# Differential attention with an fp8 FFN: normalisation and first projections by pairs of blocks, a shorter warm-up, and another order of the ending

**Profiler page.** One profiled execution on the slowest core, in us unless ns is written; L12 is line 12 of the kernel. 1 busy time (PEld: TensorE's weight loads), 2 busy tenths in 40 slices (PEclk: granted clock), 3 DMA queues, 4 the chain that ended last, 5 costly groups with the idle time before them and its releaser, 6 DMA issues.

```text
span 197.5 us, 3554 instructions
## 1 busy us (share of the span) xinstructions
PE 182.2 (92%) x1446; PEld 78.3 (40%) x1450; DVE 92.4 (47%) x218; ACT 163.6 (83%) x136; POOL 59.4 (30%) x71
## 2 busy tenths in 40 slices
PE   6899989899999999999989999999998999899940
PEld 6855334454332323242333424344342423233830
DVE  0975798431223240540472025216703697895840
ACT  2156865899999999999999999999999899998010
POOL 8526600042216142314442043235216124320000
PEclk9999999999999999999999999999999999999997
DMA  5967377780000000000277781000000000000051
GB/s 174 404 242 245 73 179 205 207 190 10 0 0 3 0 0 3 0 0 3 60 203 188 181 191 39 0 3 0 0 3 0 0 3 0 0 3 0 0 178 44
DMA packets 8149, 14.99 MB, mean 76 GB/s; under 512 B 1984, under 2 KB 5312, under 8 KB 8128
## 3 DMA queue, kind: packets, MB, share of 16 engines
q1 hardware_dynamic: 7440, 14.05, 25.5%
q10 hardware_dynamic: 688, 0.66, 1.0%
HBM read 5.26 MB, written 1.05 MB: 32 GB/s over the span
## 4 chain that ended last, share of the span: by engine, by line
PE 74%; ACT 15%; DVE 4%; POOL 1%; issue 1%; POOLq 0%; DVEq 0%
PE ps L910 29%; PE ps L898 17%; ACT probs L442 13%; PE ps L752 8%; PE ps L758 4%; PE ps L941 4%; PE ps L747 3%; PE ps L851 3%; PE ps L813 3%; DVE area L529 2%; DVE o_t L594 1%; ACT probs L430 1%; PE ps L742 1%; PE ps L947 1%; ACT L430 1%
## 5 line engine op out<-in xcount | busy, mean ns | idle before, releaser
L442 ACT ACTIVATE probs<-ps,shift 128x1536 f32<-128x1536 f32 x96 | 140.1, 1554 | 2.4 <-PE ps L898 1.6
L910 PE MATMUL ps<-probs,v_all 128*32 128x512 f32 (+3 forms) x768 | 78.1, 496 | 1.5 <-DVE o_t L594 1.5
L366 POOL TENSOR_SCALAR_AFFINE_SELECT probs<-probs 128x1024 f32<-128x1024 f32 (+1 forms) x40 | 36.7, 917 | 109.7 <-ACT probs L442 109.6
L898 PE MATMUL ps<-q_st,k_st 32*128 32x512 f32 (+3 forms) x384 | 49.8, 420 | 1.2 <-issue 0.8
L898 PEld LDWEIGHTS ps<-q_st,k_st 32*128 32x128 f32 x384 | 22.4, 182 | 58.6 <-ACT probs L442 30.4
L594 DVE STREAM_TRANSPOSE o_t<-ps 128x512 f32<-128x512 f32 x16 | 11.5, 717 | 49.5 <-PE ps L910 49.5
L910 PEld LDWEIGHTS ps<-probs,v_all 128*32 128x32 f32 x768 | 16.4, 108 | 19.6 <-issue 13.9
L752 PE MATMUL ps<-xn_t,w_q 128*128 128x512 f32 (+1 forms) x38 | 17.3, 557 | 0.8 <-ACT xn_t L393 0.8
L813 PE MATMUL ps<-area 128*128 128x512 fp8e4 x64 | 14.5, 379 | 1.0 <-DVE area L529 1.0
L430 ACT ACTIVATE probs<-ps 128x512 bf16<-128x512 f32 x16 | 9.3, 597 | 4.5 <-PE ps L813 2.7
L529 DVE TENSOR_TENSOR area<-ps,probs 128x512 fp8e4<-128x512 f32 x16 | 10.5, 687 | 1.8 <-ACT probs L430 1.7
(11 more groups left out here) (78 smaller groups left out, 117.2 us busy)
## 6 DMA issues: line engine op xcount, KB each, us to landing
q_st<-parts SPq DMA_DIRECT2D x32, 128.0 KB, 2.8
k_st<-parts SPq DMA_DIRECT2D x32, 128.0 KB, 2.8
probs<-L_ffn_w_gating SPq DMA_DIRECT2D x4, 512.0 KB, 7.8
probs<-L_ffn_w_linear SPq DMA_DIRECT2D x1, 1024.0 KB, 13.1
w_q<-L_attn_Wqkv SPq DMA_DIRECT2D x2, 384.0 KB, 5.8
out<-probs SPq DMA_DIRECT2D x3, 256.0 KB, 3.0
x_sb<-L_attn_x SPq DMA_DIRECT2D x2, 256.0 KB, 4.2
x_sb<-L_attn_x ACTq DMA_DIRECT2D x2, 256.0 KB, 4.5
```

The lines of the kernel that those rows point to most:

```text
L366: pool.affine_select(out=blocks, in_=blocks, pattern=pattern, compare_op=ALU.is_ge, fill=0.0, base=0, channel_multiplier=-1).then_inc(mask ...
L442: act.activation(probs[:, at:at + PER_UNIT, :].rearrange("p s u -> p (s u)"), ps[:, 3 * (n % 2):3 * (n % 2) + 3, :].rearrange("p b n -> p ...
L898: ins = pe.matmul(ps[:, bank, at:at + wide * P], k_st[rows, g % STACKS, kb * P:(kb + 1) * P], q_st[rows, g % STACKS, queries], start=True, ...
L910: ins = pe.matmul(ps[32 * j:32 * j + 32, 6, q0 % HALF:q0 % HALF + wide * P], v_all[:, g % HG, kb, 32 * j:32 * j + 32], probs[:, slot + j, ...
```

**Timings so far.**

| what | before |
|---|---|
| median of the timed runs | 199.0 us |
| the profiled execution's own time | 199.27 us |
| its span | 197.5 us |
| first exponential of attention starts | 38.01 us |
| ScalarE busy | 163.6 us (83%) |
| of that the 96 exponentials | 140.1 us, 1541 ns each at the median |
| ScalarE idle before exponentials | 2.4 us on the page, 1.6 us of it before scores |
| TensorE busy | 182.2 us (92%) |
| VectorE busy | 92.4 us (47%) |
| last store issued | 191.11 us |

**Task.**

```python
xn = _layernorm(x, axis=-1)
# attention
qkv = xn @ Wqkv
q1, k1, q2, k2, v = jnp.split(qkv, [C, 2 * C, 3 * C, 4 * C], axis=-1)
...
lam = jnp.exp(jnp.dot(lambda_q1, lambda_k1)) - jnp.exp(jnp.dot(lambda_q2, lambda_k2)) + LAMBDA_INIT
A1 = _causal_sdpa(q1, k1, v)
A2 = _causal_sdpa(q2, k2, v)
diff = A1 - lam * A2
rms = jnp.sqrt(jnp.mean(diff * diff, axis=-1, keepdims=True) + EPS)
diff = (1.0 - LAMBDA_INIT) * (diff / rms)
attn = diff.transpose(0, 2, 1, 3).reshape(Bx, Tx, Cfull) @ Wproj
# feed-forward, products of fp8 operands
activations = gelu(_qdot(xn, w_gating[0])) * _qdot(xn, w_gating[1])
out = x + attn + _qdot(activations, w_linear)
```

**Patch.** Normalisation goes by pairs of blocks: the even block on VectorE as before, the odd one on ScalarE (Identity with a scale and a bias). Transposes, their copies and the first two projections (now 256 columns wide) go by pairs too. The warm-up has 14 products instead of 18. The chain of the softmax bound is cut into five pieces behind different FFN chunks. Two chunks of the attention change places, values of groups 5 and 6 come due one unit sooner, the FFN's down products and VectorE's work of the second branch are reordered. In the ending the residual and the projection of blocks 0 and 1 are started at units 83 and 87, those of blocks 2 and 3 wait until the last values; ScalarE copies blocks 0 to 3 and 6 out of PSUM, VectorE adds the residual to blocks 4, 5 and 7. The branch on the flag is written with a register compared by If_eq.

```diff
 CHUNKS = [
     [(0, 4, 0)], [(3, 1, 384), (1, 3, 128)], [(2, 2, 256), (6, 2, 768)], [(0, 4, 512)], [(4, 4, 512)],
-    [(1, 4, 512)], [(7, 1, 896), (5, 3, 640)], [(2, 4, 512)], [(3, 4, 512)],
+    [(7, 1, 896), (5, 3, 640)], [(1, 4, 512)], [(2, 4, 512)], [(3, 4, 512)],
 ]
...
-WARM_UP = 18
+WARM_UP = 14
-Y_BANK = (7, 7, 0, 0, 1, 2, 3, 4)
+Y_BANK = (7, 7, 0, 1, 2, 2, 3, 4)
...
+REST_AT, Y_AT = 83, 87
...
-    if g < GROUPS - 2:
-        late = 5
-    elif g < GROUPS - 1:
-        late = 4
-    else:
-        late = (3, 3, 3, 3, 3, 2, 2, 2, 2)[c]
+    late = (5, 5, 5, 5, 5, 4, 3, (3, 3, 3, 3, 3, 3, 2, 2)[min(c, 7)])[g]
...
+            def odd_block(i):
+                b = 2 * i + 1
+                act.wait_ge(moved_ready, i + 1)
+                act.activation(xn[:, b, :], x_sb[:, b, :], ACT.Identity, bias=rstd[:, 3, b:b + 1],
+                               scale=rstd[:, 2, b:b + 1]).then_inc(odd_ready, 1)
...
             root(0)
+            odd_block(0)
+            root(1)
             turned(0)
-            root(1)
+            odd_block(1)
+            root(2)
+            turned(1)
+            odd_block(2)
+            root(3)
             upper(0)
+            odd_block(3)
+            upper(1)
+            turned(2)
             square_of(0)
-            upper(1)
-            turned(1)
+            turned(3)
             square_of(1)
...
+            act.activation(newton[:, 1, 112:113], newton[:, 0, 0:1], ACT.Sqrt)
+            for b in (0, 1, 2):
+                whole(b)
             act.wait_ge(ms_ready, 1)
             act.activation(newton[:, 3, 112:128], newton[:, 0, 112:128], ACT.Sqrt).then_inc(rms_ready, 1)
+            for b in (3, 6):
+                whole(b)
...
             stats_of(0)
+            spread_of(0)
+            for i in range(1, TB // 2):
+                stats_of(i)
+                even_block(i - 1)
+                spread_of(i)
+            even_block(TB // 2 - 1)
...
-                if n == 4:
-                    dve.wait_ge(norms_taken, 4)
-                    longest(0)
-                    bound(dve, own, 0)
+                if n == 3:
+                    dve.wait_ge(norms_taken, 4)
+                    bound0.longest()
+                if n == 5:
+                    bound0.heads()
+                if n == 7:
+                    bound0.all_heads()
                 if n == 9:
+                    bound0.path()
+                if n == 11:
+                    bound0.bias()
+                if n == 13:
                     dve.wait_ge(lam_in_s, 64)
...
             transposes(0)
             pe.wait_ge(wq_in, 32)
-            unit(0)
-            unit(1)
-            transposes(1)
+            for i in range(2):
+                pe.wait_ge(xt_out, i + 1)
+                for u in range(2):
+                    for k in range(KC):
+                        ins = queries_keys(u, QK_BANK[u], k, i * C, C)
+                    if i == 1:
+                        ins.then_inc(qk_ready, 1)
+                    elif u == 0:
+                        transposes(1)
+            transposes(2)
+            project_values(0, 6)
+            transposes(3)
+            project_values(1, 6)
             pe.wait_ge(picks_set, BR)
             norms_of(0)
-            project_values(0, 6)
-            project_values(1, 6)
             unit(2)
...
             def ending():
                 values_due(UNITS, 0, GROUPS)
-                for b in (2, 3):
-                    project(b, 0)
                 values_due(UNITS + 1, 0, GROUPS)
                 pe.wait_ge(out_t_ready, 3)
-                for b in range(4):
-                    project(b, 1)
+                project(0, 1)
+                project(1, 1).then_inc(y_ready, 1)
                 pe.wait_ge(res_ready, TB // 2)
-                for b in range(4, TB):
-                    project(b, 0)
+                for b in (2, 3):
+                    project(b, 0, start=True)
                     residual(b)
+                    project(b, 1).then_inc(y_ready, 1)
+                project(4, 0, start=True)
+                project(5, 0)
+                project(7, 0, start=True)
+                project(6, 0, start=True)
+                residual(6)
                 pe.wait_ge(out_t_ready, 4)
-                for b in range(4, TB):
-                    project(b, 1)
+                project(4, 1)
+                for b in (5, 6, 7):
+                    project(b, 1).then_inc(y_ready, 1)
```

More of the change, by code:

```diff
@@ L218, in diff_attention_ffn_kernel @@
         dve_general = [dve_general0, sem("dve_general1")]
-        var_ready, root_ready, xn_ready, xt_ready, xt_out, x8_ready = (sem(n) for n in (
-            "var_ready", "root_ready", "xn_ready", "xt_ready", "xt_out", "x8_ready"))
+        var_ready, root_ready, moved_ready, even_ready, odd_ready, xt_ready, xt_out, x8_ready = (sem(n) for n in (
+            "var_ready", "root_ready", "moved_ready", "even_ready", "odd_ready", "xt_ready", "xt_out", "x8_ready"))
         qk_ready, hi_ready, low_ready, v_ready, v_out = (sem(n) for n in (
@@ L298, in _ @@
             sp.wait_ge(flag_ready, 2)
-            large2 = sp.value_load(flag[0:1, 1:2], min_val=0, max_val=1)
-            with sp.If(large2 == 1):
+            large2 = sp.value_load(flag[0:1, 1:2], min_val=0, max_val=2)
+            with sp.If(large2 == 2):
                 sp.wait_ge(max_split[1], 1)
@@ L307, in _ @@
                     maxima(g)
[L308 to L311, removed]
+            for b in (0, 2):
+                sp.wait_ge(y_copied, b + 2)
                 sp.dma_start(out_rows[:, b:b + 2, :], y[:, b:b + 2, :]).then_inc(y_out, 16)
-            sp.wait_ge(y_added, 4)
+            sp.wait_ge(y_added, 1)
+            sp.dma_start(out_rows[:, 4:6, :], y[:, 4:6, :]).then_inc(y_out, 16)
+            sp.wait_ge(y_added, 2)
             sp.dma_start(out_rows[:, 7, :], y[:, 7, :]).then_inc(y_out, 16)
@@ L376, in _ @@
                     mask(g, c)
[L377 to L380, removed]
+                    if (g, c) in ((1, 2), (1, 5), (2, 5), (3, 2)):
+                        square_of(4 + ((1, 2), (1, 5), (2, 5), (3, 2)).index((g, c)))
+                    if (g, c) in ((4, 4), (5, 2), (6, 2), (7, 0)):
+                        residual(((4, 4), (5, 2), (6, 2), (7, 0)).index((g, c)))
         @block.scalar
@@ L385, in _, with root, turned @@
                 act.dma_start(x_sb[:, b:b + 2, :], x_rows[:, b:b + 2, :]).then_inc(x_in[b // 2], 16)
[L386 to L394, removed]
+            def root(i):
+                act.wait_ge(var_ready, i + 1)
+                act.activation(rstd[:, 1, 2 * i:2 * i + 2], rstd[:, 0, 2 * i:2 * i + 2], ACT.Sqrt).then_inc(root_ready, 1)
+            def odd_block(i):
[3 more added lines that the diff above has]
+                               scale=rstd[:, 2, b:b + 1]).then_inc(odd_ready, 1)
+            def turned(i):
+                act.wait_ge(xt_ready, i + 1)
+                act.activation(xn_t[:, :, i * C:(i + 1) * C], ps[:, i, :].rearrange("p (k n) -> p k n", k=KC), ACT.Copy
+                               ).then_inc(xt_out, 1)
             def upper(u):
@@ L445, in _, with whole @@
                                ).then_inc(exp_done, 1)
+            def whole(b):
+                act.wait_ge(y_ready, (1, 1, 2, 3, 4, 4, 5)[b])
+                at = C if b == 1 else 0
+                act.activation(y[:, b, :], ps[:, Y_BANK[b], at:at + C], ACT.Copy).then_inc(y_copied, 1)
+            act.activation(newton[:, 1, 112:113], newton[:, 0, 0:1], ACT.Sqrt)
+            for b in (0, 1, 2):
+                whole(b)
             act.wait_ge(ms_ready, 1)
             act.activation(newton[:, 3, 112:128], newton[:, 0, 112:128], ACT.Sqrt).then_inc(rms_ready, 1)
-            for b in (4, 6):
-                act.wait_ge(y_ready, b - 1)
-                act.activation(y[:, b, :], ps[:, Y_BANK[b], 0:C], ACT.Copy).then_inc(y_copied, 1)
@@ L451, in _ @@
-            act.wait_ge(y_copied, 2)
+            for b in (3, 6):
+                whole(b)
+            act.wait_ge(y_copied, 5)
             act.dma_start(out_rows[:, 6, :], y[:, 6, :]).then_inc(y_out, 16)
[L454 to L466, removed]
@@ new lines, in diff_attention_ffn_kernel, with __init__, longest, heads @@
+        class Bound:
+            def __init__(self, dve, own, br):
+                self.dve, self.own, self.br = dve, own, br
+                self.most, self.bounds_t = norm_most[:, br, :], bounds[:, 1, :]
+            def longest(self):
+                most = self.most
+                for i in range(2):
+                    self.own.step(self.dve.tensor_tensor(most[:, i:i + 1], most[:, i:i + 1], most[:, i + 2:i + 3], ALU.max))
+            def heads(self):
+                dve, most = self.dve, self.most
+                self.own.step(dve.tensor_tensor(most[:, 4:5], most[:, 0:1], most[:, 1:2], ALU.add))
+                self.own.step(dve.tensor_scalar(bounds[:, 0, :], most[:, 4:5].broadcast_to([P, 32]), -0.5 * MARGIN, None,
```

(133 more changed lines are left out.)

27 lines of the change are left out of this document (15 added, 12 removed).

**Forecast.** The prediction took the kernel as bound in series: dependent prologue, 96 exponentials on ScalarE, dependent ending. Prologue 1.4, middle 0.3 and ending 1.1 us summed to 2.8 us, so 196.2 us, range 194.8 to 197.9.

**Effect.** Run time went down by 3.0%.

The changed kernel takes 192.95 us (median of 4 runs, 192.83 to 193.32) against 198.97 us (median of 4 runs, 198.94 to 199.12): the ratio is 0.9699, with an interval of 0.9682 to 0.9716, so it is 3.0% faster, 6.0 us. The forecast was 196.2 us in a range of 194.8 to 197.9 us: the direction was right, the size less than half of what came.

What follows compares the result with a forecast made beforehand.

Steps and rivals of the forecast that it cites:

- The kernel is bound in series: Whole kernel: dependent prologue to 38.0 us, 96 exponentials keeping ScalarE busy, dependent ending; gain must come from the two ends.
- The prologue, forecast 1.4 us: Before the first exponential, which follows the last gelu: gains of 0.6 us and 0.8 us both carry through, 1.4 us.
- The term for the pairs and the warm-up: Prologue: first projection near 8.7 us instead of 10.05, 14 warm-up products instead of 18; 0.6 us by the FFN's start.
- The term for the softmax bound's chain: FFN: the chain makes TensorE wait 1.01 us; cut into pieces between chunks, most of that goes, 0.8 us.
- The exponentials, forecast 0.3 us shorter: Middle: ScalarE waits some 2 us in all for scores; earlier output transposes may take 0.3 us away.
- the two projections no longer stand ahead of the last values: Ending: without two projections (1.06 us) before the last values, the chain moves up about 1 us; some 0.4 us given back.
- the last issue no longer queues on SyncE: Ending: the last store no longer queues behind three others on SyncE, worth 0.5 us.
- Together 1.1 us: Ending: about 1 us from the projections, less some 0.4 us given back, plus 0.5 us from the last store's queue.
- The forecast's way to a slower kernel: Attention: TensorE waits at each chunk, ScalarE stalls some 0.4 us in ten or more units; about 200.5 us; slower 0.08.

**Why the gain was twice the forecast.**

The main cause of the measured outcome is not in the arithmetic but in TensorE's jumps over unused code behind its last product: 3.1 of the 6.4 us by which the spans differ lie behind the issue of the last store, and putting the old jumps back costs 3.4 of the 6.0 us. In the kernel before, TensorE had two skips (taken branches over the code for large scores, which these inputs never run) behind its last product. Each one holds TensorE's sequencer for 3.4 to 5.8 us, the first in part beside the last products, and brings 16 KB instruction fetches, which fall among the packets of the output's stores. With TensorE's branches left out and nothing else changed, the kernel before takes 194.67 instead of 199.23 us; with one of the two skips removed, 197.03 instead of 198.94 us; and with the two skips put back into the changed kernel, it takes 196.32 instead of 192.95 us. The change takes one skip away: it puts all that is not run into one block behind one jump. It also issues the last store 3.3 us earlier, so that its last packet is through at 190.19 us, when the remaining skip's second fetch starts. No run separates the two ways in which a skip costs time, TensorE's late arrival at the last barrier and the stores that its fetches delay.

Point by point:

- "The kernel is bound in series, a prologue, 96 exponentials and an ending, and the gain must come from the two ends." Right as to the arithmetic: the stretch of the exponentials is 142.5 us before and 142.8 us after, and all the gain is outside it.
- The prologue, forecast 1.4 us, gave 2.1 us between the two profiled executions (first exponential at 38.0 and 35.9 us), and 1.8 us against two other kernels with the old prologue (37.7 us). The term for the pairs and the warm-up, 0.6 us, was nearly right: with the pairs alone undone the kernel took 193.64 us and its first exponential started 0.7 us later. The term for the softmax bound's chain, 0.8 us, was a little small: with the chain in one piece again TensorE waits 1.02 us, the time from the FFN's start to the first exponential is 1.1 us longer, and the kernel took 194.07 us.
- The exponentials, forecast 0.3 us shorter, became 0.3 us longer. ScalarE's wait for scores did fall, from 1.6 to 1.0 us, but units 48 to 71 run at 1.47 us each where they ran at 1.43 (35.3 against 34.3 us for the 24, by the start times in the traces), while the last 24 gained 0.7 us. The 24 units take 35.3 us as well with the old branch, the old ending, normalisation by halves or the bound in one piece put back, so none of these is the cause. What is left are the changes inside the attention (order of two chunks, values due sooner, down products, VectorE's second branch); none was tried alone, and the cause stays open.
- From the last exponential to the last store's issue the forecast had about 1.1 us in all for the ending, and the trace shows 1.5 us: the two projections no longer stand ahead of the last values (the transpose follows the last exponential after 1.2 and not 2.4 us), and the last issue no longer queues on SyncE. Part of that queue was the skips' doing too: before, one issue beside a fetch took 1.60 us, and with TensorE's branches left out and the ending unchanged it took 0.39 us, and the stretch 9.9 instead of 10.6 us.
- The step that failed: "Together 1.1 us" for the ending. The sum stopped at the issue of the last store and took the 6.4 us behind it as fixed. It fell to 3.3 us. The branch on the flag was part of the change and was given no price, and the profile of the kernel before had two hints: the last 128 KB store took 5.1 us to land where its twin on ScalarE's queue took 2.7, and the page listed instruction fetches as a DMA queue of its own. With the old branch alone put back into the changed kernel, the stretch behind the last store's issue was 6.7 us again.
- The forecast's way to a slower kernel, TensorE waiting for masks or transposes and ScalarE stalling in ten or more units, did not occur: ScalarE waited for scores five times before (1.6 us) and five times after (1.0 us).

The parts do not add up singly, because two of them cover for each other. Put back one at a time, the old branch costs 3.4 us, the old ending 3.2 us, the softmax bound in one piece 1.1 us, and normalisation and first projections by halves 0.7 us: 8.4 us for a gain of 6.0. The old ending makes the last store 1.6 us later and by that alone lets it run into the remaining fetch for another 1.2 us; the old branch adds a fetch that reaches even a last store issued at 187.9 us. Only with the new branch and the new ending together is the last store free of them.

The Trainium skill, in "Runtime: NRT & Kernel Launch", section "Instruction fetch mechanics", says that the sequencer streams code in 16 KiB blocks through a DMA queue of its own, and that a taken branch whose target lies outside the current window must fetch it before going on. This case's traces agree: fetches of 16,384 bytes on queue 8, a branch of 3.76 us in the changed kernel with a fetch inside it, and neither in the ending of the kernel with the branches left out. The same section of the Trainium skill calls the crossing of a block boundary mostly hidden. The trace agrees for the stretch of the exponentials, with ten fetches and ScalarE waiting for scores 1.0 us in all. The fetches of the skips at the end are not hidden: with them the last store of the kernel before landed in 5.1 us, without them in 2.4 us.

**What to carry to other kernels.**

Look at the stretch between the last store's issue and the end of the span, and at when each engine reaches the last barrier: an engine that computes nothing any more can still be the last. Put code that is seldom run behind as few jumps as possible where they stand after the last product, above all while the output is being stored. A store that lands in twice the time of its twin is a reason to look for what else moved data at that moment. Price every hunk of a diff, those of control flow too.

**What the runs showed of the hardware.**

- A taken compare-and-branch of TensorE over the unused code took 3.4 to 3.9 us in seven kernels from where its sequencer met it (2.1 to 2.6 us of that beside the last products), a second right behind it 5.6 to 5.8 us in two. The page "Advanced Engine Details and Errata", section "Control Flow Timing", of the Trainium skill gives about 108 ns for a compare-and-branch; SyncE's short one at the end took 38 ns, and TensorE's here were 31 to 54 times that figure, with fetches in them.
- The 16 KB fetches of the endings took 0.92 to 1.98 us, the longest where two overlapped. In all four kernels where one met the last store, some 5 or 6 of that store's packets went out behind it one after another at 0.1 to 0.27 us each, and the store of 128 KB landed in 4.1 to 6.0 us; where none met it, in 2.4 to 2.9 us. That these packets share one DMA engine with the fetches is read from this pattern and was not tried by itself.
- In the old ending one issue of a store on SyncE ran into the first skip's fetch and was stretched with it: 1.60 us beside a fetch of 1.31 us (kernel before), 1.57 us beside one of 1.31 us (changed kernel with the old ending), 1.21 us beside one of 0.92 us (kernel before with one skip removed), and 0.39 us where there was no fetch.
